# Transformer block with conditioning: weights on a second queue and a reordered opening, an f32r output projection, two projections moved between fc1 products, freed buffers as staging

## The chip, the cores and the metric

The kernel runs on the 8 cores of one Trainium2 chip. All run the same program on 8 sequences each, with all weights on every core, and don't talk to each other. The metric is device time in microseconds of the slowest core. TensorE is PE in the profile (its weight loads PEld), VectorE is DVE, ScalarE is ACT, GpSimd is POOL and SyncE is SP.

## The reference

One block on x (64 sequences, 64 tokens, 288 channels) with conditioning vectors (64 x 288), in float32:

```python
ada = silu(c) @ W_ada + b_ada
shift_msa, scale_msa, gate_msa, shift_mlp, scale_mlp, gate_mlp = split(ada, 6)
h = layernorm(x) * (1 + scale_msa) + shift_msa
qkv = h @ W_qkv + b_qkv                       # 16 heads of 18
attn = softmax(q * 18**-0.5 @ k.T)            # within a sequence
x = x + gate_msa * ((attn @ v) @ W_proj + b_proj)
h = layernorm(x) * (1 + scale_mlp) + shift_mlp
x = x + gate_mlp * (gelu(h @ W_fc1 + b_fc1) @ W_fc2 + b_fc2)     # hidden 1152
```

## The kernel before

A core has 512 tokens in four tiles of 128 (NT = 4); two tiles (two sequences each) make a half of 256 tokens. The engines run lists written out by hand, each in its own order, tied by semaphores. No engine overtakes within its list, so an instruction that waits holds all that follow.

**Split products.** The products with W_qkv, W_fc1 and W_fc2 run in f32r, a reduced format. Each operand is an upper part (rounded to f32r) and a lower part (the rest), and a product is the sum of upper times upper, lower times upper and upper times lower. The 288 input channels are blocks A and B of 128 and a rest R of 32, whose parts lie as copies in one block of 128 rows. So there are seven passes (`PASSES`, L54; `FIRST_PASSES`, L56, orders them otherwise for the first q and k products). ScalarE writes upper parts (`split_hi` L352, `t1_hi` L374, `t2_hi` L411), POOL the lower parts of weights (L323 to L336), VectorE those of tokens (`t1_lo` L590, `t2_lo` L687) and the rests of W_qkv (`rest_lo` L495). The output projection is the exception: it is a plain f32 product of three matmuls (`project` L947) with `ot`, copied from PSUM by `take_ot` (L405).

**Opening.** SP issues cond, the first half of x, and, after a row of constants was written, the bias and `w_ada_first` (L257 to L261), then W_qk in three, the second half of x, W_v, the late conditioning weights, W_fc1 in three and W_proj. PE runs 28 warm matmuls without a use (L978, `WARM_UP`), then the first conditioning products (L995), 2 more warm ones, the transposes of the result (L1000), the transposes of the normalised tokens (L1003), 5 warm ones, and `q_and_k(0, [0, 1, 2])` (L1006), whose last pass R needs `t1_lo(0, 2)` and `rest_lo`. VectorE computes the statistics and three Newton steps for 1/sqrt (L504 to L538, begun by a shift and a subtraction on the bits), normalises (L568) and applies scale and shift for blocks A and B (`modulate`, L578); ScalarE does that for the rest (`modulate_rest`, L364). POOL fills constants with memsets meanwhile (L304 to L319).

**Middle.** PE alternates q and k products of the second half, scores, transposes of probabilities, weighing of values (`weigh_values`) and transposes of outputs (`transpose_outputs`, two halves with `ident` and `fold`). For tile p, VectorE does `softmax(p, b)` (maximum L600, subtraction L607), `outputs(p)` (L645) and `add_attention(t)` (L650, gate and residual), ScalarE the exponentials and the copies out of PSUM. Between these, ScalarE's list has the splits of W_fc1 and W_fc2. After `add_attention(1)` come the statistics of the second norm, `ln2(0)`, `ln2(1)`, `outputs(3)` and `t2_lo(0)`. PE then runs fc1 chunk by chunk (9 chunks of 128 channels, `up`), fc2 (`down`) for tiles 0 and 1, and the same for the second half. Here `project(2)` stands between the transposes of the second norm (L1045) and `project(3)` behind the first two fc1 chunks (L1050).

**PSUM.** Three banks are used in turn in the order of `RING_ORDER` (L64): who claims a bank waits for the reader of its use three places before.

**SP behind the opening.** fc2's weights come in three loads into the buffers of W_qk and W_v once these are split (L271 to L274). Then it stores the late conditioning rows to DRAM (`store_ada`) and loads them back spread over the tokens (`spread_ada`: gate_a, mod_b, gate_b, six DMAs, L291 to L294) into `ada_space`.

## Time and profile before

| | us |
|---|---|
| median of 3 runs | 103.92 (102.81 to 104.11) |
| profiled execution, its time | 102.23 |
| its span, slowest core (core 5) | 100.2 |
| spans of the other cores | 98.3 to 98.9 |
| PE busy, core 5 | 91.9 (92%) |
| DVE busy | 60.5 (60%) |
| ACT busy | 52.0 (52%) |
| POOL busy | 33.2 (33%) |

How to read it: times in the trace count from the start of a core's span. A busy share is an average over stages with different limits, and idle time matters only on the chain of work that ended last. A line number is that of the kernel before. In a row of the timeline, "x38" is the number of merged instructions, and the bracket says how long the engine was idle before and for whom it waited.

### The profile page before, as it was taken

To read this page: it belongs to the slowest core of one execution; us is meant where nothing else is said; L and a number is where in the kernel's file an instruction comes from. 1 tells how busy PE (TensorE), PEld (TensorE's weight loads), DVE (VectorE), ACT (ScalarE), POOL (GpSimd) and SP (SyncE) were. 2 spreads that over 40 slices of the span, in tenths; PEclk is the share of its full clock that TensorE was granted. 3 is DMA by queue.
4 is the path that set the end of the run, shared out by engine and by line. 5 is a ranking of instruction groups with operands and counts; after the bars stand their busy time and mean duration, and the time that the engine had idled before them with its cause. 6 is when DMAs were issued, how large, how long until landed. Compare 5 with 4: busy or idle time off the path is not lost.

```text
span 100.2 us, 2424 instructions; the slowest of 8 cores (98.3 to 100.2 us)
## 1 busy us (share of the span) xinstructions
PE 91.9 (92%) x963; PEld 77.5 (77%) x963; DVE 60.5 (60%) x196; ACT 52.0 (52%) x108; POOL 33.2 (33%) x36
## 2 busy tenths in 40 slices
PE   4996997999999999999999779979999999999960
PEld 1342766999789999978859664858999999999950
DVE  5178477984993523087678892566998714553320
ACT  5000479359648797955651850563982305994000
POOL 6991093800000947999500000032785000000000
PEclk9999999999999999999999975999999999999999
DMA  0989999999961499993000000000000111000001
GB/s 17 161 218 271 353 254 239 222 275 401 357 218 41 74 216 155 228 217 68 0 7 0 0 0 0 0 7 0 0 3 0 37 29 59 0 0 0 29 30 59
DMA packets 5134, 10.62 MB, mean 106 GB/s; under 512 B 672, under 2 KB 2754, under 8 KB 5028
## 3 DMA queue, kind: packets, MB, share of 16 engines
q1 hardware_dynamic: 5060, 10.48, 40.1%
q8 instruction: 7, 0.11, 0.5%
q14 instruction: 3, 0.02, 0.1%
q0 software_dynamic: 64, 0.01, 0.1%
HBM read 9.86 MB, written 0.63 MB: 105 GB/s over the span
## 4 chain that ended last, share of the span: by engine, by line
PE 72%; DVE 12%; DMA 7%; ACT 3%; issue 2%; SPq 0%; DVEq 0%
PE ring L972 14%; PE ring L869 13%; PE ring L846 11%; PE ring L953 9%; PE score L910 8%; DMA ada_space<-in_w_ada_first 7%; PE pt L919 3%; PE ring L879 3%; PE score L814 2%; PE pv L931 2%; PE ring L888 2%; PE pv L995 2%; ACT pt L370 1%; DVE ring L654 1%; DVE x L656 1%
## 5 line engine op out<-in xcount | busy, mean ns | idle before, releaser
L869 PE MATMUL ring<-tok,wfc 128*128 128x256 f32 x126 | 15.4, 281 | 0.1
L869 PEld LDWEIGHTS ring<-tok,wfc 128*128 128x128 f32 x126 | 14.9, 188 | 0.7 <-issue 0.6
L846 PE MATMUL ring<-tok,wqkv 128*128 128x256 f32 x112 | 14.7, 284 | 0.7 <-ACT tok L377 0.5
L846 PEld LDWEIGHTS ring<-tok,wqkv 128*128 128x128 f32 x112 | 13.4, 188 | 2.2 <-issue 1.0
L972 PE MATMUL ring<-wfc,g_hi 128*128 128x288 f32 x72 | 14.4, 294 | 0.0
L341 POOL TENSOR_TENSOR g_lo<-g,g_hi 128x256 fp32r<-128x256 f32 x9 | 6.9, 770 | 20.9 <-ACT g_hi L428 20.7
L336 POOL TENSOR_TENSOR wfc<-fc_stage,wfc 128x1152 fp32r<-128x1152 f32 (+1 forms) x3 | 7.9, 2648 | 14.7 <-ACT wfc L355 14.7
L423 ACT ACTIVATE g<-ring,bfc 128x256 f32<-128x256 f32 x18 | 8.3, 464 | 8.1 <-PE ring L869 7.8
L972 PEld LDWEIGHTS ring<-wfc,g_hi 128*128 128x128 f32 x72 | 11.5, 188 | 0.0
L972 PE MATMUL ring<-wfc,g_lo 128*128 128x288 f32 x36 | 10.6, 294 | 0.0
L953 PE MATMUL ring<-wproj,ot 126*128 126x288 f32 (+1 forms) x24 | 8.9, 500 | 0.6 <-DVE x L656 0.6
L895 PE MATMUL score<-warm 128*128 128x512 bf16 x28 | 7.6, 438 | 1.5 <-DVE warm L707 1.5
L910 PE MATMUL score<-qkt 18*64 18x64 f32 x256 | 8.8, 220 | 0.0
L910 PEld LDWEIGHTS score<-qkt 18*64 18x64 f32 x256 | 7.8, 133 | 1.1 <-issue 0.5
L396 ACT ACTIVATE probs<-probs 128x512 f32<-128x512 f32 x8 | 5.0, 629 | 6.3 <-DVE probs L607 6.3
L428 ACT ACTIVATE g_hi<-g 128x256 fp32r<-128x256 f32 x18 | 7.5, 418 | 0.6
L953 PEld LDWEIGHTS ring<-wproj,ot 126*128 126x128 f32 (+1 forms) x24 | 4.6, 222 | 3.5 <-issue 1.9
L895 PEld LDWEIGHTS score<-warm 128*128 128x128 bf16 x28 | 3.0, 111 | 5.5 <-issue 1.8
L600 DVE TENSOR_REDUCE row_max<-score 128x8 f32<-128x512 f32 x8 | 5.5, 688 | 2.1 <-PE score L910 1.8
L972 PEld LDWEIGHTS ring<-wfc,g_lo 128*128 128x128 f32 x36 | 6.7, 187 | 0.0
L607 DVE TENSOR_TENSOR probs<-score,row_max 128x512 f32<-128x512 f32 x8 | 5.5, 692 | 1.9 <-PE pt L919 1.6
L795 DVE TENSOR_TENSOR g_lo<-g,g_hi 128x256 fp32r<-128x256 f32 x9 | 3.8, 425 | 4.5 <-ACT g_hi L428 4.5
(135 smaller groups left out, 153.6 us busy)
## 6 DMA issues: line engine op xcount, KB each, us to landing
fc_stage<-in_w_fc SPq DMA_DIRECT2D x3, 576.0 KB, 18.3
ada_space<-in_w_ada_late SPq DMA_DIRECT2D x1, 1296.0 KB
ada_space<-ada_scratch SPq DMA_DIRECT2D x4, 288.0 KB, 9.8
ada_space<-ada_scratch SPq DMA_DIRECT2D x2, 576.0 KB, 10.4
qk_stage<-in_w_qk SPq DMA_DIRECT2D x3, 288.0 KB, 8.4
qk_stage<-in_w_fc SPq DMA_DIRECT2D x2, 432.0 KB, 13.5
ada_space<-in_w_ada_first SPq DMA_DIRECT2D x1, 648.0 KB
x_sb<-in_x SPq DMA_DIRECT2D x2, 288.0 KB, 7.0
```

Of the source, the lines that this page charges most:

```text
L336: pool.tensor_tensor(lo, raw, hi, ALU.subtract).then_inc(s_w_lo, 1)
L341: pool.tensor_tensor(g_lo[:, c, :], g32[:, c % 2, :], g_hi[:, c, :], ALU.subtract).then_inc(s_g_lo[0], 1)
L423: nc.scalar.activation(g32[:, c % 2, :], bank("fc1", g_, c)[:, 0:HT], ACT.Gelu_apprx_tanh, bias=bfc1[:, c:c + 1]).then_inc(s_gelu, 1)
L428: nc.scalar.activation(g_hi[:, c, :], g32[:, c % 2, :], ACT.Copy).then_inc(s_g_hi, 1)
L600: v.tensor_reduce(row_max[:, b, :], score[b][:, :].rearrange("p (n k) -> p n k", k=L), AXIS_X, ALU.max).then_inc(s_max, 1)
L607: v.tensor_tensor(probs[:, 4 * b:4 * b + 4, :].rearrange("p c (s k) -> p c s k", s=2), score[b][:, :].rearrange("p (c s k) -> p c s k", s= ...
L846: last = mm(places[n][:, which * HT:(which + 1) * HT], wqkv[:, of_w, cols(which * GROUPS + chunks[n])], tok[:, of_tok, half(g_)], start=k ...
L869: last = mm(to[:, 0:HT], wfc1[:, of_w, cols(n)], tok[:, of_tok, half(g_)], start=k == 0, stop=k == len(PASSES) - 1)
L895: mm(place[:, :], warm[:, 0:P], warm[:, :], start=True, stop=True)
L910: last = mm(score[b][odd * L:(odd + 1) * L, at:at + L], qkt[rows, c, 0, seq], qkt[rows, c, 1, seq], start=True, stop=True)
L953: last = mm(to[:, 0:C], ot[0:rows, t % 2, n, :], wproj[0:rows, n, :], start=n == 0, stop=n == 2)
L972: last = mm(to[:, 0:C], a[:, c, cols(t % TH)], wfc2[:, w, c, :], start=False, stop=c == FC - 1 and a is g_lo)
```

## The change

- **Two queues.** `w_ada_first` is issued by ScalarE as its first instruction; SP issues x first and cond second.
- **Opening.** 19 warm matmuls instead of 28. The two conditioning results have a bank each, and ScalarE copies the first when its products are done. `modulate_rest` runs in two halves, the first ahead of `t1_hi(0, 0)`, the second behind `t1_hi(0, 1)`. VectorE modulates blocks A and B before both `t1_lo`. The shift before 1/sqrt is folded into one operation with a factor of -0.5. Three small operations (`low_row_masks`) are new ahead of the statistics.
- **Projection.** It is one in f32r with seven passes. `take_ot` writes upper parts, VectorE's new `ot_lo` (two operations a tile) the lower ones; W_proj is split by ScalarE (a new entry ahead of W_fc1's), POOL, and for its rest `proj_rest_lo` on VectorE behind `softmax(1, 1)`. The last two heads' outputs are written as three copies (`outputs_rest`).
- **Order.** `project(2)` and `project(3)` stand behind fc1 chunks 1 and 2. In the lists of PE, ScalarE and VectorE several entries of tiles 0 to 3 are exchanged. Warm matmuls (two, twice) stand around `transpose_outputs(2)` and `weigh_values(3)`. `ot_bank` of tile 2 is a bank of its own.
- **Staging.** W_fc1's first block is loaded into the space of `w_ada_first` when that was read, W_proj into W_v's buffer; the third fc2 load waits for W_proj's split, and `mod_b` for the split of fc1's first block.

```diff
-WARM_UP, WARM_UP_ROWS, WARM_UP_LAST = 28, 2, 5
+WARM_UP, WARM_UP_ROWS, WARM_UP_LAST, WARM_GAP = 19, 2, 5, 2
...
-              + [("v", 2), ("ot", 0), ("pr", 0), ("ot", 1), ("pr", 1), ("v", 3), ("ot", 2), ("pr", 2)]
-              + [("fc1", 0, c) for c in range(2)] + [("pr", 3)]
-              + [("fc1", 0, c) for c in range(2, FC)] + [("fc2", 0), ("fc2", 1)]
+              + [("v", 2), ("ot", 0), ("pr", 0), ("ot", 1), ("pr", 1), ("v", 3)]
+              + [("fc1", 0, c) for c in range(2)] + [("pr", 2), ("fc1", 0, 2), ("pr", 3)]
+              + [("fc1", 0, c) for c in range(3, FC)] + [("fc2", 0), ("fc2", 1)]
...
+        fc1_stage = [ada_space[:, 0:FF], fc1_late[:, 0, :], fc1_late[:, 1, :]]
+        proj_stage = v_stage[:, :, :]
...
+            sp.dma_start(x_sb[:, 0:TH, :], x[:, 0:TH, :]).then_inc(s_x[0], 16)
             sp.dma_start(cond_t[0:KADA, :, :], cond).then_inc(s_cond, 16)
-            load_x(0)
             sp.wait_ge(s_one_row, 2)
             sp.dma_start(wada_first[KADA:KADA + 1, 2, :], b_ada[0:2 * C].unsqueeze(0)).then_inc(s_ada_first, 16)
-            sp.dma_start(wada_first[0:KADA, :, :], w_ada_first).then_inc(s_ada_first, 16)
...
-            for n in range(3):
-                sp.dma_start(fc1_stage[:, n, :], w_fc1[n]).then_inc(s_fc1_ld[n], 16)
-            sp.dma_start(wproj[:, :, :], w_proj).then_inc(s_proj_ld, 16)
+            for n in (1, 2, 0):
+                if n == 0:
+                    sp.wait_ge(s_mod_mm, 2)
+                sp.dma_start(fc1_stage[n], w_fc1[n]).then_inc(s_fc1_ld[n], 16)
+            sp.wait_ge(s_w_lo, 4)
+            sp.wait_ge(s_qkv_lo, 2)
+            sp.dma_start(proj_stage[:, :, :], w_proj).then_inc(s_proj_ld, 16)
             for n, chunks in enumerate(fc2_groups):
-                sp.wait_ge(s_w_lo, 2 if n < 2 else 4)
-                sp.wait_ge(s_qkv_lo, 1 if n < 2 else 2)
+                if n == 2:
+                    sp.wait_ge(s_w_lo, 5)
+                    sp.wait_ge(s_proj_lo, 1)
                 sp.dma_start(fc2_stage[n], w_fc2[:, chunks, :]).then_inc(s_fc2_ld[n], 16)
...
+            sp.wait_ge(s_w_lo, len(QKV_LOWS) + 2)
             spread_ada(mod_b, C, s_mod_b)
...
         def _(act):
+            act.dma_start(wada_first[0:KADA, :, :], w_ada_first).then_inc(s_ada_first, 16)
...
             split_hi(0, QK_SPLIT - 1)
+            modulate_rest(0, 2)
             t1_hi(0, 0)
-            modulate_rest()
             t1_hi(0, 1)
+            modulate_rest(2, SH)
...
             take_qk(1, 0)
-            split_hi(QKV_SPLIT, QKV_SPLIT + 1)
+            split_hi(PROJ_SPLIT, PROJ_SPLIT + 1)
...
-            split_hi(QKV_SPLIT + 1, QKV_SPLIT + 2)
+            split_hi(FC1_FIRST, FC1_FIRST + 1)
...
-            split_hi(QKV_SPLIT + 2, FC1_SPLIT)
+            split_hi(FC1_FIRST + 1, FC1_FIRST + 2)
             take_qk(1, 3)
             take_pt(1, 1)
-            split_hi(FC1_SPLIT, FC1_SPLIT + 1)
+            split_hi(FC1_FIRST + 2, FC1_SPLIT)
+            split_hi(FC2_SPLIT, FC2_SPLIT + 1)
...
             exp(2, 1)
+            take_ot(1)
             take_pt(2, 0)
             take_pt(2, 1)
-            take_ot(1)
...
-                v.tensor_scalar(shifted[:, ts], var_eps[:, ts].bitcast(I32), 1, None, ALU.logical_shift_right).then_inc(step, 1)
-                dve.wait_ge(step, k + 2)
-                v.tensor_scalar(rstd[:, ts].bitcast(I32), shifted[:, ts], -1.0, float(RSQRT_SEED), ALU.mult, ALU.add).then_inc(step, 1)
+                v.tensor_scalar(rstd[:, ts].bitcast(I32), var_eps[:, ts].bitcast(I32), -0.5, float(RSQRT_SEED), ALU.mult, ALU.add).then_inc(step, 1)
...
+            def ot_lo(p):
+
+                dve.wait_ge(s_ot_hi, p + 1)
+                hi, raw = ot[:, p % 2, :, :], ot_bank(p)
+                v.tensor_tensor(hi[:, A_LO:R:2, :], raw[:, 0:2 * P].rearrange("p (a b) -> p a b", a=2), hi[:, A_HI:B_LO:2, :],
+                                ALU.subtract).then_inc(s_ot_lo, 1)
+                v.scalar_tensor_tensor(hi[:, R, :], hi[:, R, :], lo_rows[:, 0:1], raw[:, 2 * P:3 * P], ALU.mult, ALU.add).then_inc(s_ot_lo, 1)
...
             softmax(1, 1)
+            proj_rest_lo()
             outputs(0)
+            ot_lo(0)
             outputs(1)
             softmax(2, 0)
+            softmax(2, 1)
             add_attention(0)
-            softmax(2, 1)
+            ot_lo(1)
...
             outputs(3)
             t2_lo(0)
+            ot_lo(2)
+            ot_lo(3)
...
-                for n, rows in enumerate(PROJ_ROWS):
-                    last = mm(to[:, 0:C], ot[0:rows, t % 2, n, :], wproj[0:rows, n, :], start=n == 0, stop=n == 2)
+                waits = {(A_HI, A_HI): (s_ot_hi, t + 1), (A_HI, A_LO): (s_ot_lo, 2 * t + 1), (R, R): (s_ot_lo, 2 * t + 2)}
+                for k, (of_w, of_o) in enumerate(FIRST_PASSES):
+                    if (of_w, of_o) in waits:
+                        pe.wait_ge(*waits[of_w, of_o])
+                    last = mm(to[:, 0:C], ot[:, t % 2, of_o, :], wproj[:, of_w, :], start=k == 0, stop=k == len(PASSES) - 1)
...
             values(2)
+            weigh_values(1)
             transpose_outputs(0)
-            weigh_values(1)
             scores(2, 0)
             project(0)
             scores(2, 1)
+            transpose_outputs(1)
             transpose_probs(2, 0)
-            transpose_outputs(1)
             scores(3, 0)
             transpose_probs(2, 1)
+            project(1)
             scores(3, 1)
-            project(1)
             weigh_values(2)
             values(3)
             transpose_probs(3, 0)
             transpose_probs(3, 1)
+            pe.wait_ge(s_sub, 2 * NT)
+            keep_warm(score[0], WARM_GAP)
             transpose_outputs(2)
             weigh_values(3)
+            keep_warm(score[0], WARM_GAP)
             transpose_second_norm(0)
-            project(2)
             transpose_second_norm(1)
             transpose_outputs(3)
             pe.wait_ge(s_w_lo, len(QKV_LOWS) + FC1_SPLIT - QKV_SPLIT)
             up(0, 0, 2)
+            project(2)
+            up(0, 2, 3)
             project(3)
-            up(0, 2, FC)
+            up(0, 3, FC)
```

## Rows read from the trace of the kernel before

**Rows 1.** The page, part 4: the chain that ended last, by engine.
```profile
PE 72%; DVE 12%; DMA 7%; ACT 3%; issue 2%; SPq 0%; DVEq 0%
```

**Rows 2.** All cores: span, mean granted TensorE clock.
```profile
core 1: 98.9 us, clock 1.000
...
core 5: 100.2 us, clock 0.981
```

**Rows 3.** Timeline, core 5, 0 to 18 us (start, duration, engine, line, operation).
```profile
0.75 1.28 ACT L346 ACT_TABLE_LOAD   x1 [0.75 <-PEq L1107]
...
2.50 0.33 SPq L261 DMA_DIRECT2D ada_space<-in_w_ada_first  x1
...
5.59 0.82 DVE L502 BATCH_NORM_STATS2 stats<-x_sb 128x6 f32<-128x288 f32 x2 [2.25 <-DMA x_sb<-in_x]
...
9.83 1.51 PE L995 MATMUL pv<-ada_space,cond_t 96*32 96x128 f32 x36 [0.78 <-DMA ada_space<-in_w_ada_first]
...
12.75 0.43 DVE L585 TENSOR_TENSOR score<-score,mod_t 128x256 f32<-128x256 f32 x1 [0.21 <-PE score L814]
...
13.96 1.26 ACT L370 ACTIVATE pt<-pt,mod_t 128x64 f32<-128x64 f32 x4
...
15.38 0.72 ACT L355 ACTIVATE wqkv<-qk_stage 128x576 fp32r<-128x576 f32 x1
...
17.45 0.74 PE L846 MATMUL ring<-tok,wqkv 128*128 128x256 f32 x4 [0.24 <-DVE tok L594]
```

**Rows 4.** The page, part 2: GB/s moved in the 40 slices (2.5 us each).
```profile
GB/s 17 161 218 271 353 254 239 222 275 401 357 218 41 74 216 155 228 217 68 0 7 0 0 0 0 0 7 0 0 3 0 37 29 59 0 0 0 29 30 59
```

**Rows 5.** VectorE's and POOL's timelines, core 0 (L574 is the same on core 5).
```profile
4.15 0.82 DVE L502 BATCH_NORM_STATS2 stats<-x_sb 128x6 f32<-128x288 f32 x2 [0.82 <-DMA x_sb<-in_x]
...
5.29 1.91 DVE L518 TENSOR_SCALAR var_eps<-moments 128x2 f32<-128x2 f32 x1
...
10.45 0.37 DVE L574 TENSOR_SCALAR h<-x_sb,moments,rstd 128x96 f32<-128x96 f32 x1
...
5.05 2.12 POOL L315 MEMSET v<- 128x2432 f32 x1
```

**Rows 6.** Timeline of PE, core 1, from 17.5 us.
```profile
17.94 4.59 PE L846 MATMUL ring<-tok,wqkv 128*128 128x256 f32 x38 [0.24 <-DVE tok L594]
```

**Rows 7.** Timeline of PE, core 5: a values product and a projection.
```profile
39.88 1.19 PE L879 MATMUL ring<-wqkv,tok 128*128 128x288 f32 x7
...
43.70 1.92 PE L953 MATMUL ring<-wproj,ot 126*128 126x288 f32 x6
```

**Rows 8.** Timeline of ScalarE, core 5: a split of W_fc1, and `take_ot(0)`.
```profile
38.58 1.16 ACT L355 ACTIVATE wfc<-fc_stage 128x1152 fp32r<-128x1152 f32 x1
...
42.70 0.49 ACT L409 ACTIVATE ot<-ring 128x384 f32<-128x384 f32 x1
```

**Rows 9.** Timeline of VectorE, core 5: a maximum, and the statistics after `add_attention(1)`.
```profile
43.82 0.69 DVE L600 TENSOR_REDUCE row_max<-score 128x8 f32<-128x512 f32 x1
...
53.60 0.46 DVE L502 BATCH_NORM_STATS2 stats<-x 128x6 f32<-128x288 f32 x1
```

**Rows 10.** Timeline, core 4: those statistics, the first fc1 and fc2 products.
```profile
54.19 0.46 DVE L502 BATCH_NORM_STATS2 stats<-x 128x6 f32<-128x288 f32 x1
...
62.68 2.05 PE L869 MATMUL ring<-tok,wfc 128*128 128x256 f32 x14
...
72.82 0.29 PE L967 MATMUL ring<-bfc,ones 128*128 128x288 f32 x1
```

**Rows 11.** The instructions of `ada_scratch`, core 5: durations in ns, times to landing.
```profile
L286 SPq DMA_DIRECT2D ada_space<-ada_scratch x6: 591/628/1072, 31.7 to 35.3; - x6
...
DMA to landing us min/median/max: 5.4/10.4/12.0
```

**Rows 12.** Busy time by stretch, core 5 (PE, PEld, DVE, ACT, POOL, clock, DMA, GB/s).
```profile
58.80:63.00 4.20, 4.20 (x13) 2.56 (x14) 1.95 (x7) 0.30 (x3) 0.00 (x0) 0.59 0.00 0
```

## What I expect and why

> **What bounds the kernel now.** I read the page first, for its chain: 72% of it is PE, so what counts is where PE waits and how much it is given [rows 1]. The view of all cores says which core sets the time: core 5 with 100.2 us and a granted clock of 0.981, while the others lie between 98.3 and 98.9 us; core 1, never throttled, is among the slowest of these [rows 2]. So one sum must hold for core 5 and for core 1. The profiled execution took 102.23 us around a span of 100.2, 2.0 outside it; the median of the runs is 103.92, 1.7 above the profiled one. I work out differences in the profiled trace and take them from 103.92.
>
> Three stretches matter. In the opening PE does nothing useful until 9.83, when the first conditioning weights have landed, and is continuously fed only from 17.45, when the R pass of the first q and k products may start [rows 3]. From there to about 54 us PE has nearly no gaps. Then VectorE's second layer norm holds it, and from the first fc1 products on it is full again to the last fc2 product.
>
> **The opening, the landing.** `w_ada_first` moves from fourth place on SP (issued 2.50) to the head of ScalarE's queue, which begins at 0.75 [rows 3]. That is 1.75 earlier. It landed at 9.58, so at 7.8 if the transfer keeps its length, and L995 would start at 8.05 instead of 9.83. Bytes allow it: x, cond and these weights are about 1.0 MB, and the slices of 2.5 us show 161, 218 and 271 GB/s from 2.5 on, so they had moved 0.99 MB by 7.5 us and 1.55 MB by 9.6 [rows 4]; a third of that was the q and k weights, issued right behind. The Trainium skill (DMA: Bandwidth & Descriptors, Issuing engines are not separate DMA queues) says that a second issuing engine saves only the time to initiate, all running on the same 16 DMA engines. By that rule nothing but the 1.75 us is to be had, which is what the row gives me too; a second queue that takes bandwidth from x is a rival below.
>
> From the start of L995 to the first modulation at 12.75 there are 2.92 us (products, two warm matmuls, two transposes, copies) [rows 3], so the weights allow it at 10.97. The cut from 28 to 19 warm matmuls doesn't bind: at the fast rate nine of them are some 2 us, and the old 28 ended before or at the landing.
>
> **The opening, the norm.** On core 0 x had landed at 4.15, 1.4 us before core 5, and yet both ended the normalisation at 10.82. The reason stands in core 0's rows: `var_eps` (L518), a tiny operation, took 1.91 us and ended at 7.20, just after POOL's memset of v2 ended at 7.17; the last normalisation (L574) has the same start and length on both cores [rows 5]. VectorE waited for POOL. The memset stays, so an earlier x gives nothing, and since `var_eps` can start 1.14 after x (4.15 to 5.29) x is free to land up to 6.0. What does give is the removed shift, 0.26 us: normalisation ends at 10.55, two copies follow (0.45 us), modulation starts at 11.0. Both branches meet at 11.0, 1.75 earlier than 12.75. The three operations of `low_row_masks` lie in VectorE's wait for x.
>
> From modulation to the R pass: four modulations of 0.42 now run without t1_lo between them, so `t1_hi(0,1)` starts 1.7 behind the first. Behind it stand 0.27 for t1_hi itself and half of `modulate_rest` (0.63 of 1.26), and then the 2.07 us from the split at 15.38 to 17.45, in which nothing changes [rows 3]. Sum 11.0 + 1.7 + 0.9 + 2.07 = 15.7. Core 5 gains 1.8; core 1, whose R pass was at 17.94 [rows 6] because its weights landed later, gains 2.2, since the norm is the common floor. I take 2.1 for the slowest core. Upper end 2.4; lower end 0.4, from the rivals.
>
> **Projection in f32r.** A projection was 6 recorded f32 passes in 1.86 us of PE (1.92 with the drain); seven f32r passes of the same width, like a values product (1.19 with the drain, started every 0.13), take 0.93 [rows 7]. Four times 0.93 gives 3.7 us of PE time back, but two of the four lie where PE waits. The price is elsewhere:
> - ScalarE: one split more (w_proj, 864 wide, about 0.9). It takes the slot of the first fc1 split, and all fc1 splits slide back, so one of 1.16 us now stands between `take_pt(1,1)` and `take_ot(0)` [rows 8]. PE's earlier product gives it no slack there. `take_ot(0)` starts at 43.76 instead of 42.70 and ends at 44.25 (all times here in core 5's old clock, before the opening's gain is taken off).
> - VectorE: `ot_lo`, two operations on 256 and 128 columns out of PSUM, 0.7 us by the kin of L585 (0.43 for 256 columns out of PSUM [rows 3]); four times 2.8 us. Were it free the middle would gain 0.7 twice, the lower bound below. `proj_rest_lo` (0.5) falls into an idle stretch of 4 us. `outputs_rest` writes three copies, +0.15.
> - Order: VectorE waits for `take_ot(0)` before `outputs(1)`. From 44.28: ot_lo 0.7, outputs(1) 1.2, softmax(2,0) and (2,1) 2.84, attention 0.96, ot_lo(1) 0.7, softmax(3,0) 1.42, sums 0.4, softmax(3,1) 1.42, attention 0.96, sums 0.46 (a softmax is two operations like the 0.69 of L600 [rows 9]), waits 0.1: 55.4. This point was 54.06 [rows 9], so it comes 1.3 later. PE's work in those 11 us adds up to some 9.5 us; it is no longer the bound.
>
> Then the second norm: minus 0.2 (shift), plus 0.15; h(1) at 61.1. `outputs(3)` 1.2 and the transposes of `ot` 0.6 stand before fc1: first fc1 product at 62.9. Before, an unthrottled core started it 8.49 after its statistics (core 4: 54.19 to 62.68), that is 62.1 here. So 0.8 lost. From there to the first fc2 product it was 10.14 [rows 10]: nine chunks, one projection and its wait. Now nine chunks of 0.85 (7.7) and two short projections (1.9), no wait: 9.5. 0.6 won. The middle is +0.2, nearly nothing: the bounds are -0.3, if copy and subtraction overlap better, and +1.3, if fc1 gains nothing.
>
> **Staging.** Proj and fc2 loads wait for freed buffers; they land around 28 to 33 and are wanted at 29 and later. But SP now stands behind `proj_rest_lo` (34.4 in new time), and behind it are the third fc2 load, four stores and `gate_a`. The stores cost 0.42 each and about 2 us to land, so gate_a is issued from 36.9 to 38.4, two spreads of 0.6 to 1.1. The six spreads took 5.4 to 12.0 us to land, median 10.4, with five others in flight [rows 11]. The two of gate_a now go ahead of the other four, with only the third fc2 load beside them, so I take the shortest: there at 43.8; attention(0) wants it at 47.2. Hidden, with 3 us of cover. POOL ends its subtractions 2 us later, long before they are read.
>
> **The clock.** On core 5 the clock fell to 1.2 GHz from 58.8 to 62.2 (0.59 granted over 58.8 to 63.0 [rows 12]) and cost 1.9: its statistics came 0.6 earlier than core 4's [rows 9, 10], and it ended 1.3 later, core 4's span being core 1's 98.9. It fell after a stretch in which PE waited for VectorE. The change puts 4 warm matmuls (0.9 us) in there, but takes project(2) (1.86) out, and 62.9 - 55.6 still holds only some 3.9 us of PE work. I therefore expect a fall on some core as now, in the first fc1 products. Cost unchanged, 0.
>
> **Sum.** 103.92 - 2.1 + 0.2 = 102.0.
>
> **Rivals.**
> 1. The warm matmuls do hold the clock on all cores. For it: one core of eight fell, so it is near the edge. Against: PE's share of that stretch gets smaller. Then another 1.9 off: 100.1.
> 2. x and `w_ada_first` share the DMA engines and x lands late. x went first and alone, and still landed only at 5.59 on core 5 [rows 3]. The Trainium skill (same page, Queues, rings and completion order) has each DMA engine alternate between queues packet by packet. If x lands at 7.1 instead of by 6.0, the norm and the R pass come 1.1 later: gain 1.0, time 103.1. The same time results if the table load of 1.28 stays ahead of the DMA issue on ScalarE [rows 3].
> 3. Falls of the clock on more places, for instance in the first q and k products since less warm work stands before: +1.9, time 103.9.
> 4. Slower: `gate_a` late. At 12.0 us to landing it comes at 50.4 in new time, 3.2 after attention(0) wants it, and all of VectorE waits: 102.0 + 3.2 = 105.2. It decides from a landing of about 9 us on; above the old time from 11.
>
> **Chances.** Forecast 0.42 (its own range 101.0 to 103.0), rival 1 0.25, rival 2 0.15, rival 3 0.10, rival 4 0.08. A measurement here tells about 2% from no change, that is 101.84 and 106.0. Faster: 0.19 of the forecast, rival 1 (0.25) and 0.04 of the others: 0.48. Slower by more than 2% needs rival 4 together with a fall of the clock: 0.05. Same: 0.47. Range 99.7 (rival 1 with the upper bound of the opening) to 104.0 (rival 3).
>
> **What will show it.** Right: L995 near 8.1, first modulation near 11.0 on every core, R pass 15.6; `take_ot(0)` behind an fc1 split with VectorE idle before the first `ot_lo`; fc2 issued about 9.5 after fc1. Wrong: `bn_stats` after 6; a DMA named as what `attention(0)` waits for; a granted clock of 1.000 on all cores (rival 1), or below 0.97 on several.

## The result, and the profile after

The changed kernel took 107.55 us (median of 4 runs, 106.92 to 107.81) beside 103.45 us (4 runs, 102.81 to 104.11) of the kernel before: ratio 1.042, 95% interval 1.030 to 1.054. It is slower by 4%. I forecast 102.0, range 99.7 to 104.0. Here and below medians are over all executions and ratios over those in which no die was disturbed; for e1 to e4, e9, e14 and e15 there are too few of these for a ratio.

The profiled execution took 106.92 us. Its cores (span, mean granted TensorE clock), to be read beside [rows 2]:

```profile
core 0: 101.4 us, clock 0.924
core 1: 104.4 us, clock 0.910
core 2: 103.7 us, clock 0.908
core 3: 105.0 us, clock 0.919
core 4: 100.9 us, clock 0.943
core 5: 104.4 us, clock 0.918
core 6: 102.5 us, clock 0.967
core 7: 102.1 us, clock 0.916
```

No core keeps 2.4 GHz throughout; before, one of eight lost it. Below, a fall is a stretch in which the granted clock drops to 1.2 GHz. Cores 0 and 4 are 3 to 4 us shorter than cores 1, 3 and 5. What they have in common is the thread of this study. The page of core 3, part 2 (the clock and the rate of the transfers in 40 slices of 2.6 us):

```profile
PEclk9999985999999999999955559999998899999997
...
GB/s 24 268 224 286 300 247 205 258 340 194 267 92 0 0 6 136 50 131 141 166 242 218 13 0 0 0 6 0 3 0 0 0 62 28 29 0 0 9 47 56
```

The clock falls twice, at the end of the opening and in the middle. More bytes move in the first 8 us than before (268 and 224 GB/s in slices 2 and 3, before 161 and 218 [rows 4]). The opening of core 3, timeline (start, duration, engine, line, operation, idle time before it and what ended it):

```profile
0.76 0.39 SPq L263 DMA_DIRECT2D x_sb<-in_x  x1
0.76 0.40 ACTq L356 DMA_DIRECT2D ada_space<-in_w_ada_first  x1
...
8.86 0.82 DVE L518 BATCH_NORM_STATS2 stats<-x_sb 128x6 f32<-128x288 f32 x2 [1.66 <-DMA x_sb<-in_x]
9.23 0.22 ACT L358 ACTIVATE cond_t<-cond_t 96x24 f32<-96x24 f32 x1 [6.75 <-DMA cond_t<-in_cond]
...
9.51 0.87 PE L1041 MATMUL pv<-ada_space,cond_t 96*32 96x128 f32 x24 [2.17 <-ACT cond_t L358]
...
12.06 2.76 POOL L338 TENSOR_TENSOR wqkv<-qk_stage,wqkv 128x576 fp32r<-128x576 f32 x2 [4.20 <-ACT wqkv L368]
12.17 1.35 DVE L586 TENSOR_SCALAR h<-x_sb,moments,rstd 128x256 f32<-128x256 f32 x1
...
13.72 1.25 DVE L586 TENSOR_SCALAR h<-x_sb,moments,rstd 128x256 f32<-128x256 f32 x1
...
13.95 0.30 PE L855 MATMUL score<-ident,h 128*128 128x128 f32 x1 [2.08 <-DVE h L587]
...
15.31 0.90 PE L855 MATMUL score<-ident,h 128*128 128x128 f32 x3 [1.06 <-DVE h L587]
...
15.93 0.43 DVE L598 TENSOR_TENSOR score<-score,mod_t 128x256 f32<-128x256 f32 x1 [0.50 <-PE score L855]
```

Three things differ from [rows 3, 5]. x, issued 0.45 us earlier than before, arrives later: statistics start at 6.47 to 8.86 on the eight cores instead of 4.13 to 6.11. cond, which had been there long before it was needed, is now what the conditioning products wait for on this core. And a normalisation of 256 columns takes 1.35 and 1.25 us while POOL's first subtraction (L338) runs. On core 4 both were over as POOL began, and the same instruction takes 0.41:

```profile
10.13 0.41 DVE L586 TENSOR_SCALAR h<-x_sb,moments,rstd 128x256 f32<-128x256 f32 x1
10.74 0.40 DVE L586 TENSOR_SCALAR h<-x_sb,moments,rstd 128x256 f32<-128x256 f32 x1
...
11.13 2.78 POOL L338 TENSOR_TENSOR wqkv<-qk_stage,wqkv 128x576 fp32r<-128x576 f32 x2 [3.25 <-ACT wqkv L368]
```

On core 0 they take 0.41 and 0.40 as well; the second had begun 0.16 us before POOL did. The six others have at least one stretched normalisation of 1.25 to 1.55 us, and exactly these six lose the clock in the opening. Small operations stretch too: on cores 2, 5 and 6 the one in front of the normalisation (L546, 128 x 2, else 0.16) takes 1.23 to 1.28. Busy time by stretch on core 3 (PE, PEld, DVE, ACT, POOL, granted clock, DMA, GB/s):

```profile
11.90:15.00 3.10, 0.30 (x1) 0.14 (x1) 3.03 (x6) 0.59 (x2) 2.62 (x2) 1.00 1.07 248
15.00:18.40 3.40, 3.09 (x11) 1.93 (x11) 2.71 (x9) 1.66 (x6) 0.00 (x0) 0.50 0.97 218
...
52.50:62.80 10.30, 10.30 (x115) 9.70 (x111) 6.92 (x20) 3.38 (x7) 2.46 (x2) 0.50 0.55 120
```

PE had 0.30 us of work in 3.1 us and was then granted 1.2 GHz. The second fall covers 10.3 us of the middle. VectorE's timeline on core 3 there, and PE's with the marks I use below:

```profile
47.69 0.43 DVE L663 TENSOR_TENSOR ot<-ring,ot 128x256 fp32r<-128x256 f32 x1 [5.62 <-ACT ot L422]
...
48.29 0.25 DVE L633 RECIPROCAL rden<-pv 128x16 f32<-128x16 f32 x1
...
49.48 0.69 DVE L613 TENSOR_REDUCE row_max<-score 128x8 f32<-128x512 f32 x1
...
52.14 0.46 DVE L681 TENSOR_TENSOR ring<-ring,ada_space 128x288 f32<-128x288 f32 x1
```

```profile
43.30 1.18 PE L920 MATMUL ring<-wqkv,tok 128*128 128x288 f32 x7
...
47.80 1.17 PE L999 MATMUL ring<-wproj,ot 128*128 128x288 f32 x7 [0.47 <-ACT ot L422]
...
51.61 0.66 PE L960 MATMUL pt<-ident,probs 128*128 128x128 f32 x4 [0.85 <-ACT probs L409]
...
68.92 1.85 PE L910 MATMUL ring<-tok,wfc 128*128 128x256 f32 x14
70.61 1.09 PE L999 MATMUL ring<-wproj,ot 128*128 128x288 f32 x7
71.54 0.99 PE L910 MATMUL ring<-tok,wfc 128*128 128x256 f32 x7
...
78.25 0.29 PE L1013 MATMUL ring<-bfc,ones 128*128 128x288 f32 x1
```

I cut every profiled execution at three marks of PE: V, the start of `values(2)` (end of the opening's influence); F, the first fc1 product; D, the first fc2 product. All are starts in us:

| | V | V to F | F to D | D to end |
|---|---|---|---|---|
| before, core 3 (no fall) | 40.14 | 22.21 | 10.32 | 26.1 |
| before, core 5 (one fall, middle) | 39.88 | 23.85 | 10.33 | 26.1 |
| after, core 3 (opening and middle) | 43.30 | 25.62 | 9.33 | 26.7 |
| after, core 0 (fall in the middle) | 39.12 | 26.32 | 9.34 | 26.6 |
| after, core 6 (fall in the opening) | 44.12 | 23.00 | 9.33 | 26.1 |

Core 3 against itself: 3.2 us lost before V, 3.4 between V and F, 1.0 won up to D, 0.6 lost behind it, together the 6.2 us of the two spans (98.8, 105.0). Without a fall, V to F is 23.0, and F to D is 9.34. Of the 3.2 before V, 2.9 are there already at the first modulation, which stood at 13.00 on core 3 before:

```profile
13.00 0.43 DVE L585 TENSOR_TENSOR score<-score,mod_t 128x256 f32<-128x256 f32 x1 [0.21 <-PE score L814]
```

From there to V core 3 takes 27.37 us, exactly as core 0, which kept its clock (before: 27.14). On the five cores whose fall in the opening lasts 6.8 us instead of 3.4 it takes 28.1 to 28.5. So on core 3 the late norm is nearly the whole of the opening's loss; on the others the fall adds 0.8 to 1.1 us.

### The profile page after: what moved, and what is told of

Same layout as the page of the kernel before. It is cut to its first block, busy times and chain, and to the rows that moved or that the text cites. A ratio compares the mean times of both kernels' runs of the same rounds, so it can differ in the third digit from the quotient of the medians.

```text
span 105.0 us, 2434 instructions; the slowest of 8 cores (100.9 to 105.0 us)
## 1 busy us (share of the span) xinstructions
PE 92.4 (88%) x962; PEld 81.8 (78%) x962; DVE 67.7 (65%) x203; ACT 53.0 (50%) x109; POOL 34.4 (33%) x37
## 4 chain that ended last, share of the span: by engine, by line
PE 63%; DVE 17%; DMA 8%; ACT 6%; issue 2%; DVEq 0%
PE ring L1018 14%; PE ring L910 14%; PE ring L887 11%; DMA x_sb<-in_x 8%; PE score L951 7%; PE ring L999 3%; PE pt L960 3%; ACT wfc L368 3%; DVE h L586 2%; PE ring L936 2%; PE ring L920 2%; PE score L855 2%; PE ring L929 1%; DVE o_sb L655 1%; DVE row_max L613 1%
## 5 line engine op out<-in xcount | busy, mean ns | idle before, releaser
L1018 PE MATMUL ring<-wfc,g_hi 128*128 128x288 f32 x72 | 14.9, 301 | 0.0
L1018 PEld LDWEIGHTS ring<-wfc,g_hi 128*128 128x128 f32 x72 | 12.0, 196 | 0.0
L951 PE MATMUL score<-qkt 18*64 18x64 f32 x256 | 10.2, 240 | 0.0
L951 PEld LDWEIGHTS score<-qkt 18*64 18x64 f32 x256 | 9.1, 151 | 1.1 <-issue 0.9
L936 PE MATMUL score<-warm 128*128 128x512 bf16 x23 | 7.1, 463 | 1.5 <-DVE warm L734 1.5
L729 DVE TENSOR_TENSOR ring<-ring,ada_space 128x144 f32<-128x144 f32 x8 | 2.1, 311 | 7.1 <-PE ring L1018 7.1
L855 PE MATMUL score<-ident,h 128*128 128x128 f32 x16 | 3.2, 320 | 3.7 <-DVE h L587 3.1
L960 PE MATMUL pt<-ident,probs 128*128 128x128 f32 x32 | 5.6, 309 | 0.8 <-ACT probs L409 0.8
L394 ACT ACTIVATE qkt<-ring 128x512 f32<-128x512 f32 x8 | 4.8, 596 | 3.1 <-PE ring L887 3.1
```

The costliest lines, as they stand in the source:

```text
L855: return nc.tensor.transpose(to[:, at:at + P], h[:, t % TH, cols(n)], ident[:, :])
L936: mm(place[:, :], warm[:, 0:P], warm[:, :], start=True, stop=True)
L951: last = mm(score[b][odd * L:(odd + 1) * L, at:at + L], qkt[rows, c, 0, seq], qkt[rows, c, 1, seq], start=True, stop=True)
L960: last = nc.tensor.transpose(pt_ps[b][:, cols(n)], probs[:, 4 * b + n, :], ident[:, :])
L1018: last = mm(to[:, 0:C], a[:, c, cols(t % TH)], wfc2[:, w, c, :], start=False, stop=c == FC - 1 and a is g_lo)
```

## The experiments

Theories. A: the second queue makes x and cond late. P: VectorE and POOL hold each other up in the opening. B: in the middle VectorE's order (`ot_lo(0)` ahead of `outputs(1)`) delays the softmaxes, PE idles and loses the clock (B1), or the cheaper projection alone does that (B2). C: 19 warm-up matmuls are too few. Unless said otherwise an edit is made to the changed kernel. Times of the kernel before in the same four sets: 103.94 (e1 to e4), 103.36 (e5 to e8), 102.81 (e9 to e12), 103.04 (e13 to e15). What a kernel's median cannot decide I argue from single cores of one profiled execution.

**e1, the first loads in their old order on SP.**

```diff
+ sp.dma_start(cond_t...)        # ahead of x
  sp.dma_start(x_sb[:, 0:TH, :]...)
  ...
+ sp.dma_start(wada_first[0:KADA, :, :], w_ada_first)...   # behind the bias row
- act.dma_start(wada_first[0:KADA, :, :], w_ada_first)...
```

> The changed kernel, but the first loads are issued as before: all by SP, cond ahead of x, the bias row and then w_ada_first. Theory A (the load on ScalarE's queue shares the DMA engines with x and cond, and both come late): x is back at 4.1 to 6.1 us on every core, silu at 2.6, w_ada_first's products start at 9.5 to 9.9, the normalise instructions of VectorE are over before GpSimd's first subtraction (about 0.41 us each, not 1.25 to 1.55), the first modulation starts at about 12.5 on all cores. It gives back about 1.5 to 2 us: 105.5 us. Theory B (the middle and its clock falls carry most of the loss): at most 1 us comes back, over 106.5, and the granted clock still falls at 47 to 64 us on most cores. Theory C (the shorter warm-up of 19 matmuls loses the clock of the opening): TensorE now waits from 7 or 8 to 9.5 us for w_ada_first, the clock still falls at 12 to 20 us, and the time is still above 106.5.

Measured: 104.09 us (103.88 to 104.44), 3.5 less than the changed kernel. Core 1, timeline:

```profile
2.77 0.22 ACT L358 ACTIVATE cond_t<-cond_t 96x24 f32<-96x24 f32 x1 [0.74 <-DMA cond_t<-in_cond]
...
5.35 0.82 DVE L518 BATCH_NORM_STATS2 stats<-x_sb 128x6 f32<-128x288 f32 x2 [1.26 <-DMA x_sb<-in_x]
9.27 0.41 DVE L586 TENSOR_SCALAR h<-x_sb,moments,rstd 128x256 f32<-128x256 f32 x1
...
9.63 0.86 PE L1041 MATMUL pv<-ada_space,cond_t 96*32 96x128 f32 x24 [2.31 <-DMA ada_space<-in_w_ada_first]
```

x starts the statistics at 4.52 to 6.49, the norm is unstretched on all cores. It gives more than I expected of A: V is at 39.6 to 41.4 instead of 39.1 to 44.1, although three of eight cores still lose the clock in the opening (at 11.3 to 11.9 us; PE had waited for w_ada_first until 10.1 to 10.3). Five lose it in the middle.

An early x does not bring an early norm, though. On five of the eight cores the last of the three new small operations (`low_row_masks`), which takes 0.50 us on the other three, lasts until POOL's memsets end at 7.18 (core 0):

```profile
3.58 3.62 DVE L760 TENSOR_SCALAR lo_rows<-lo_rows 128x2 f32<-128x2 f32 x1
```

The statistics stand behind it in VectorE's list. On these five the normalisation starts at 9.73 to 9.80 instead of 9.27.

**e2, cond ahead of x** on SP, `w_ada_first` still on ScalarE's queue.

> The changed kernel with one exchange: cond is issued ahead of x on SP's queue; w_ada_first stays on ScalarE's queue. Theory A in its first form (what is issued later waits behind what is issued earlier): cond lands by 4 us, the products start when w_ada_first is there, near 8 us, 0.5 to 1.5 us earlier than in the changed kernel; x stays at 6.5 to 8.9 us, so the normalise instructions still run beside GpSimd's subtraction at 1.25 to 1.55 us and the first modulation does not come earlier than 14 us on most cores: 106.5 to 107.5 us. Theory A in its second form (the two queues share the engines whatever the order): cond is still not there before 6 us, and nothing changes.

Measured: 107.58 us (107.49 to 108.4): no change. silu starts at 5.02 to 7.08 instead of 6.80 to 9.23, so neither form of A holds as written: going first helps cond, but alone on SP (e1) it was at 2.5 to 3.0. x stays late (7.03 to 9.26); the products start at 7.40 to 8.81. On four cores the normalisation looks unstretched at 0.41, but only because POOL had held the small operations ahead of it: on core 0 it starts 5.4 us behind the statistics, in e10 3.3 behind. Earlier weights are worth nothing while x is late.

**e3, 28 warm-up matmuls.**

```diff
- WARM_UP, ... = 19, 2, 5, 2
+ WARM_UP, ... = 28, 2, 5, 2
```

> The changed kernel with 28 warm-up matmuls instead of 19 ahead of the modulation's products. Theory C (the shorter warm-up loses the clock of the opening): no fall of the granted clock before 21 us on any core, and 1 to 2 us less, 106 us. Theory A (the clock falls since TensorE waits for the late normalise between the products and its transposes): the warm-up now ends at 9 to 10 us, the falls at 12 to 20 us stay on several cores, and the time stays within 1 us of 107.5.

Measured: 105.91 us (105.03 to 106.24), 1.6 less. No core falls in the opening; seven of eight fall in the middle. C is borne out in effect, but the edit does two things: the products start later (8.92 to 10.29), so ScalarE's splits and POOL's subtractions do too, and the normalisations take 0.41 on seven cores. On core 5 one takes 1.34, and the clock holds there all the same, so the longer warm-up has a part of its own. e10 separates the two.

**e4, e1 and e3 together.**

> Both edits together: first loads issued by SP alone in the order of before, and 28 warm-up matmuls. Theory A and C together: the opening is that of the kernel before except for the shorter norm chain and the order of the modulation, the granted clock is 1.0 up to 40 us on all cores, the R pass of the first products at 17 to 17.5 us; what is left against the kernel before (103.5) is the middle: theory B (a middle that thins TensorE's work and loses the clock at 47 to 64 us) says 105 us or more, with falls in the middle on most cores; if the middle costs nothing by itself, 103.0.

Measured: 105.09 us (104.1 to 105.62). No fall in the opening, and now all eight cores fall in the middle, at 45.6 to 51.3 us, V to F 24.45 to 26.33. So the opening of before does not save this middle: theory B. Core 4 by stretch (columns as above):

```profile
42.15:46.70 4.55, 4.08 (x82) 3.68 (x79) 2.26 (x7) 2.96 (x6) 4.26 (x3) 1.00 0.95 170
46.70:57.00 10.30, 9.98 (x109) 8.95 (x109) 6.36 (x13) 3.94 (x7) 4.80 (x3) 0.50 0.58 136
```

**e5, the order of the middle** (on e4).

```diff
  outputs(0)            # VectorE
+ outputs(1)
  ot_lo(0)
- outputs(1)
  ...
+ take_v(2)             # ScalarE, ahead of the first fc2 split and bfc2
+ take_ot(0)
```

> The kernel of e4 (opening of before, 28 warm-up matmuls) with VectorE's order in the middle changed: outputs(1) ahead of ot_lo(0), and ScalarE takes ot(0) ahead of the first fc2 split and bfc2. In e4 VectorE waited 5.62 us at ot_lo(0) for ot, and softmax(2,0) began at 46.15 us on core 4 where it began at 44.40 before. Theory B1 (this wait delays the chain of softmaxes, TensorE's work of 42 to 50 us is spread thinner, and so the clock falls at 45 to 51 us): softmax(2,0) starts by 44.6, the granted clock stays at 1.0 on most cores, fc1 starts at 62 to 63 us instead of 64.9 to 67.0, and the time is 102.0 us or less. Theory B2 (it is the thinner projection, 0.93 us of matmuls in place of 1.86, that loses the clock, whatever VectorE's order): the clock still falls at 45 to 51 us on most cores and the time is 104 or more, at most 1 us below e4's 105.1.

Measured: 102.06 us (101.86 to 103.14), ratio to before 0.985, interval 0.969 to 1.000; 3.0 less than e4. VectorE on core 4:

```profile
41.75 0.26 DVE L633 RECIPROCAL rden<-pv 128x16 f32<-128x16 f32 x1 [3.52 <-PE pv L972]
...
42.98 0.42 DVE L663 TENSOR_TENSOR ot<-ring,ot 128x256 fp32r<-128x256 f32 x1
...
43.58 0.68 DVE L613 TENSOR_REDUCE row_max<-score 128x8 f32<-128x512 f32 x1
```

softmax(2,0) starts at 43.58; in e4 it was 46.15. Core 4 keeps its clock, and PE is without a gap where it had been lost:

```profile
41.60:46.20 4.60, 4.60 (x87) 4.20 (x84) 3.53 (x9) 4.18 (x8) 4.31 (x3) 1.00 1.00 224
```

Seven of eight cores keep it, with V to F at 21.5 to 22.4. Over the four executions of each, 1 to 5 cores have a mean granted clock below 0.985, in e4 5 to 8. B2 alone falls: the cheap projection is the same in both. The one core that falls, core 7, is the one on which the attention waits longest for `gate_a`, the transfer of my rival 4:

```profile
49.78 0.47 DVE L681 TENSOR_TENSOR ring<-ring,ada_space 128x288 f32<-128x288 f32 x1 [1.69 <-DMA ada_space<-ada_scratch]
```

On cores 0 and 3 it waits 1.08 and 0.50. PE then waits 1.22 us for `ot_lo(1)` behind it, until 51.12, and the fall begins at 50.98.

**e6, ten extra matmuls** ahead of PE's waits in the middle of e4 (two in each of `transpose_outputs(0)` and `(1)`, three in each of `project(0)` and `(1)`), order unchanged.

> The kernel of e4 with its order left as it is, but TensorE runs extra matmuls of the warm-up's kind ahead of its waits in the middle: two before each of transpose_outputs(0) and (1), three before each of project(0) and (1), ten in all. They compute nothing that is used. Theory B1 and B2 both say that what costs is the fall of the granted clock: the falls at 45 to 51 us vanish, the chain of VectorE stays 1.7 us late, fc1 starts at 62.5 to 63.5 us, and the time is 102 to 103 us. A theory in which the clock has no part (the waits alone cost the time) says that ten matmuls more on the busiest engine make it slower: 106 us or more.

Measured: 103.47 us (103.08 to 105.49), ratio to before 1.007 (1.001 to 1.013), 1.6 less than e4. Busier by ten useless matmuls and faster: the clock has a part of its own. But it holds only to 59.6 us; four cores fall between 59.6 and 64.0, and without a fall V to F is 23.64 instead of 23.0.

**e7, e5 and e6 together**, and **e8, e7 with `w_ada_first` issued third on SP**, ahead of SP's wait for the zeroed rows.

> Both edits of e5 and e6 together. If the order alone keeps the clock (B1), the ten matmuls add nothing but their 2 us of TensorE, most of it in waits: the time is that of e5, 102.0, or up to 0.5 us more. If the thinner projection loses it (B2), this kernel is the first without falls in the middle and beats e5 by 2 us: 101.5 us, below the kernel before.

> The kernel of e7 with w_ada_first issued by SP third, right behind cond and x and ahead of SP's wait for the zeroed rows (only the bias row needs that wait). Theory A (what made x and cond late was a second queue beside SP's, not the earlier issue): x stays at 4 to 6.2 us, silu stays early, the load is issued some 0.9 us earlier than before and the products start at about 9.0 instead of 9.4 to 10.3 where the 28 warm-up matmuls are over by then; at most 0.7 us less than e7. The rival (any earlier w_ada_first takes the DMA engines from x): x comes 1 us or more later, and the time is no better than e7's.

Measured: e7 103.04 us (102.12 to 103.27; ratio 0.991, 0.984 to 0.998), e8 102.35 (102.27 to 103.11; ratio 0.987, 0.976 to 0.997). In e7 the ten matmuls cost 1.5 us of V to F (23.37 for 21.84) and three cores fall at 60 us, where e5 had none: filling is a poor substitute for order. In e8 x is not late (4.1 to 5.5), but the products start at 9.03 to 10.54, since the 28 warm-up matmuls still run.

**e9, the order of e5 on the changed kernel**, its opening kept.

> The changed kernel with its own opening (two queues, 19 warm-up matmuls), and only the edit of e5 in the middle: outputs(1) ahead of ot_lo(0) on VectorE, take_ot(0) ahead of the first fc2 split and bfc2 on ScalarE. Theory (two separate losses, the opening 2.5 to 3 us by e1 and e4, the middle 3 us by e5 against e4): the middle's 3 us come back, the opening's falls at 12 to 20 us stay on most cores, and the time is 104.5 to 105 us. Rival (one loss: what is late in the opening is what loses the clock in the middle, and e5 was only possible with the opening of before): the falls of the middle stay on most cores and the time is 106.5 or more.

Measured: 104.00 us (102.68 to 104.45), 3.5 less than the changed kernel. Six cores fall in the opening, as before the edit; V to F is 21.5 without a fall in it. The losses are two. On cores 2, 3, 6 and 7 PE stops for 1.3 to 2.0 us inside `scores(3, 1)`, and exactly these fall at 54.6 to 56.7 (see e11). Core 1, with x at 6.71 and an unstretched norm, spans 96.4 us.

**e10, POOL waits for the norm.**

```diff
  for done, (n, raw, hi, lo) in enumerate(QKV_LOWS):
+     if done == 0:
+         pool.wait_ge(s_xhat, TH)
```

> The changed kernel with one wait more: GpSimd begins its first subtraction of the q and k weights only when VectorE has normalised both tiles. Theory P (the two engines hold each other up where their work overlaps): the normalise instructions take 0.41 us on all cores instead of 1.25 to 1.55 on six, the last normalise ends about 2 us earlier there, the first modulation is at 11.8 to 13.8 us instead of 13.7 to 15.9, the subtractions end by 16.5 us, in time for the first products; 1 to 1.5 us less than the changed kernel, 106.2 us. Rival (they only looked slow, as they would in any opening with late x): the durations stay above 1 us, and so does the time, 107.5.

Measured: 105.12 us (104.35 to 105.64; ratio to before 1.022, 1.015 to 1.028), 2.4 less than the changed kernel, by one wait more. Core 3, where x is late (8.25) as it was:

```profile
11.56 0.41 DVE L588 TENSOR_SCALAR h<-x_sb,moments,rstd 128x256 f32<-128x256 f32 x1
...
12.17 0.40 DVE L588 TENSOR_SCALAR h<-x_sb,moments,rstd 128x256 f32<-128x256 f32 x1
...
12.99 1.31 POOL L340 TENSOR_TENSOR wqkv<-qk_stage,wqkv 128x576 fp32r<-128x576 f32 x1 [5.13 <-DVE h L589]
13.38 0.43 DVE L600 TENSOR_TENSOR score<-score,mod_t 128x256 f32<-128x256 f32 x1 [0.35 <-PE score L857]
```

The first modulation is at 13.38 instead of 15.93, and no core falls in the opening although the warm-up is still 19. Median V is 39.85, where the changed kernel had 42.99. Cores without any fall span 97.9 to 99.4 us.

**e11, one queue, early issue, mended order, 24 warm-up matmuls** (e5's middle; `w_ada_first` third on SP as in e8).

> A combination: the kernel of e5 (order of the middle mended, one queue), with w_ada_first issued by SP third, behind cond and x, and 24 warm-up matmuls instead of 28, since in e5 and e8 the warm-up still ran until 9.0 to 10.5 us and the products waited for it. Theory: products start at 9.0 to 9.6 us on all cores instead of 9.2 to 11.0, the R pass of the first products comes 0.7 us earlier than in e5, no fall of the clock before 45 us: 101.4 us. Rival (without the last four matmuls the clock is lost at 11 to 18 us, as in e1 on three cores): 103 us.

Measured: 101.11 us (100.39 to 102.4), ratio to before 0.982 (0.978 to 0.986). The fastest kernel of the study: 1.8% below the kernel before, and by the medians some 6% below the changed one. Products start at 8.73 to 9.66 on seven cores (10.01 on the eighth, which also loses the clock in the opening); five cores have a fall later, at 52.9 to 61.5. Three of these (0, 2 and 6, at 52.9 to 53.7) follow a pause of PE that no engine ends. Core 6:

```profile
49.93 0.73 PE L951 MATMUL score<-qkt 18*64 18x64 f32 x17
52.31 0.68 PE L951 MATMUL score<-qkt 18*64 18x64 f32 x15 [1.65 <-issue]
```

"issue" means that the profile shows nothing that PE waited for. The pause lies inside `scores(3, 1)`, always at the same place in PE's list: of the 256 score products it comes before number 247 with 19 warm-up matmuls, 242 with 24 and 238 with 28, each time the same number of matmuls behind the first of the warm-up. The profile of the kernel before has none. Cores 1 and 7 pause for 0.8 us and keep the clock, with V to F at 22.6. In e9, e11, e13, e14 and e15 all 13 falls that begin between 52 and 57 us are on cores with it. A place fixed in the list points at the loading of PE's instructions: on the five cores of e11 a 16 KB transfer of the queue that the page calls "instruction" ends 1.4 to 1.7 us ahead of the pause's end. That is argued, no run tries it.

**e12, the kernel before with the two queues alone.**

```diff
+ load_x(0)
  sp.dma_start(cond_t[0:KADA, :, :], cond)...
- load_x(0)
  ...
- sp.dma_start(wada_first[0:KADA, :, :], w_ada_first)...
+ act.dma_start(wada_first[0:KADA, :, :], w_ada_first)...
```

> The kernel before with one part of the change alone: x ahead of cond on SP's queue, and w_ada_first issued by ScalarE's queue at the start. Its warm-up stays at 28 matmuls and its middle is untouched. Theory A (the second queue makes x and cond late): stats start at 6.5 to 8.9 us, silu at 6.8 or later, the first products of q and k start 1 to 1.5 us later, and the time is 104 to 105 us. The step of the forecast that it tests (w_ada_first at 7.8 us, x not later than 6.0): products at 9.0 as soon as the warm-up is over, norm unchanged, 102.8 us.

Measured: 103.51 us (102.77 to 107.36), ratio 1.005 (1.001 to 1.010). x and cond are as late as in the changed kernel (core 1):

```profile
8.50 0.82 DVE L502 BATCH_NORM_STATS2 stats<-x_sb 128x6 f32<-128x288 f32 x2 [5.16 <-DMA x_sb<-in_x]
...
9.30 0.22 ACT L346 ACTIVATE cond_t<-cond_t 96x24 f32<-96x24 f32 x1 [6.82 <-DMA cond_t<-in_cond]
```

That is theory A's cause without the rest of the change (the exchange of x and cond, which is in it too, does not matter: in e2 cond goes first and x is as late). Its price is small: the norm, at 10.09 to 12.01, meets POOL's subtraction on one core only (core 5, 1.50 us once), and 28 warm-up matmuls cover the wait. Four cores fall at 51.4 to 51.8 us in this profile, against one before. That does not show that the queue costs the untouched middle anything: over all executions 1 to 6 cores have a mean clock below 0.985 in e12, and 0 to 5 in the kernel before of the same set.

**e13, e10 and e9 together; e14, the same with 24 warm-up matmuls; e15, e10 with VectorE's half of the new order only.**

> The changed kernel, its opening with two queues kept, with the two mends together: GpSimd's first subtraction waits for the normalise of both tiles (e10), and the order of the middle (e9). If the two losses are the whole (2.4 us of e10 and 3.5 of e9 add up): 101.6 us. If what they gave back overlaps, since both work through the clock: 102.5 to 103.

> The kernel of e13 with 24 warm-up matmuls instead of 19. If the two-queue opening is worth something against one queue, this one beats e11 (101.1 us; same warm-up, same middle): 100.5 us. If the late x (6.5 to 8.9 us instead of 4 to 6.2) takes back what the earlier w_ada_first gives, it is at e11's time or up to 1.5 us above it: 101.1 to 102.6. Against e13 the five matmuls cost nothing where cond is awaited until 7.6 to 9 us, and gain only if e13 still loses the clock in the opening on some core.

> The kernel of e10 with only VectorE's half of the mended middle: outputs(1) ahead of ot_lo(0), while ScalarE's order stays as in the changed kernel (take_ot(0) behind the first fc2 split, bfc2 and take_v(2)). If the wait in front of outputs(1) was what carried the loss, nearly all of it comes back: softmax(2,0) still waits for ot_lo(0), which comes 0.7 to 1.3 us later than in e13, so 102.5 us, at most 1 us above e13. If it is ScalarE's late take_ot(0): 104.5 us, near e10's 105.1.

Measured: e13 104.18 us (14 executions, 101.61 to 104.86), ratio 0.993 (0.988 to 0.998). The four executions behind the ratio have a median of 102.0, which is 5.5 below the changed kernel, where e10's 2.4 and e9's 3.5 add up to 5.9; so the gains add up but for half a microsecond, and the 104.18 says little. e14 102.58, e15 104.90; neither median decides anything to a microsecond. The cores without a fall say more. V to F, median over them: 23.0 in e10, 22.3 in e15 (four cores, 22.0 to 23.0), 21.5 in e14. VectorE's order alone carries about half of the 1.5 us on these few cores, ScalarE's earlier `take_ot(0)` the rest. With 19 matmuls two cores of e13 still fall in the opening at 13.3, with 24 none of e14. And e14 against e11 compares two queues with one at the same warm-up and middle (e14 has e10's wait besides): V median 40.05 against 39.38. The second queue loses 0.7 us here.

## Why the prediction was wrong

**Opening, forecast 2.1 us won; measured 3.2 lost on core 3 (V 43.30 for 40.14).** The step that failed first is "x is free to land up to 6.0" together with the sentence that a second queue had 1.75 us to give and nothing to take. The weights did come near 7.8: products started at 7.29 and 7.52 us on cores 7 and 2, and at 7.40 and 7.87 on two cores of e2. But x came at 6.5 to 8.9, and cond was used at 6.8 to 9.2. That was rival 2, to which I gave 0.15; I had x at 7.1 in it, and no cond at all. The rule of the Trainium skill that I quoted for the forecast (DMA: Bandwidth & Descriptors, Issuing engines are not separate DMA queues: a second engine saves only the time to initiate) stands beside rows in which it cost x 2.0 us (median start of the statistics 7.6 for 5.6); its other rule (same page, Queues, rings and completion order), that a DMA engine alternates between queues, is the one that e12 agrees with: x starts the statistics at 6.57 to 8.50 there.

On the two cores whose norm was not stretched, core 0 and core 4, V came 0.7 and 1.1 us earlier than before. That is rival 2's gain of 1.0. My 4.7 us from first modulation to R pass were right too: core 0 took 4.65 (11.75 to 16.40). Even an x on time would not have brought my norm. I let the operations of `low_row_masks` "lie in VectorE's wait for x" at no cost; in e1 and e4 the third of them waits for POOL's memsets on most cores, and the norm ends there at 11.03 instead of my 10.55, later than the 10.82 of core 5 before.

**What no rival had: VectorE beside POOL.** I read in [rows 5] that VectorE's small operation waited for POOL's memset, took this as a fixed floor, and did not ask what the norm would meet if it moved: the next work of POOL. Splits became earlier, the norm later, and they met. The stretch adds about 1 us per instruction; e10 shows that it and what follows is worth 2.4 us. The operation held until 7.20 in e1 is the same trap, ahead of the statistics. The Trainium skill (SBUF — State Buffer, Who interferes with whom) states that `tensor_scalar` can hold or wait for the port pair shared with GpSimd, and that the loser blocks fully. The trace agrees: 1.35 and 1.25 beside L338, 0.41 without, and on core 3 the two end at 13.52 and 14.97, 0.15 us behind the two subtractions (13.37 and 14.82).

**Middle, V to F, forecast 0.8 lost.** Without a fall it is 23.00 for 22.21: 0.79 lost, for the reason given, `ot_lo(0)` waiting 5.62 us for `ot`, which now stands behind one split of W_fc1 more. **F to D, forecast 9.5**: measured 9.34. A projection is 0.93 apart (70.61 to 71.54 above). `gate_a` was hidden in the changed kernel: on core 3 `add_attention(0)` at 52.14 waits for nothing, and rival 4 is out. But that was luck in part. I had `gate_a` issued from 36.9 on, there at 43.8 with 3 us of cover. It was issued from 38.8 to 45.0 and landed at 44.5 to 51.9, with 0.6 us of cover on core 1; the attention was late as well. Where e5 brings the attention forward, it does wait.

**The clock, forecast cost 0.** This is the second failed step, worth 2.6 us on core 3 and 3.3 on core 0. I wrote "a fall on some core as now". Seven of eight cores fell in the middle, at 47.5 to 54.3 and not at 58.8, and V to F went from 23.0 to 24.6 to 26.3, up to 3.3 us more. I had worked out that VectorE's chain came 1.3 us late and that PE's work in those 11 us was down to 9.5, and drew from it only that PE "is no longer the bound". The same figure said that PE would idle inside that stretch, where no warm matmuls stand; on core 3 it waits 0.47 and 0.85 us there, and the fall begins at 52.52. e4 and e5 show the link: with that wait eight cores of eight fall in the profile, without it one. I also took the one core as the rule, from a single profile. In 56 executions of the kernel before 2.2 cores on average have a mean clock below 0.985, in six of the changed one 7.3. Rival 3 had the mechanism and a price of 1.9 once; on core 3 falls came twice, the one in the opening almost free, the one in the middle at 2.6.

The sum for core 3: 3.2 + 3.4 - 1.0 + 0.6 = 6.2 us. The forecast's terms on the same path were -2.1, +0.8, -0.6 and 0.

**Open.** Why the falls of the middle come on different cores in each run is not settled; in the kernels with the mended order a late `gate_a` and the pause inside `scores(3, 1)` go before many of them. The 0.6 us behind D on core 3 lie where the page's clock row shows 8 instead of 9, at the first fc2 products. Only among cores 0 to 3 was a clock of 0.81 granted there. Cores 6 and 7 took 26.1 from D to the end, as before, cores 4 and 5 took 26.3 and 26.4, so at most 0.3 of the 0.6 can be the edit's.

## What to carry to other kernels

Before moving a load earlier, ask what else is in flight then, and read what each later arrival meets: on this kernel the second queue cost x 2.0 us, and the norm then met POOL. Where an engine's operation stretches beside another engine's, treat the pair as one resource in the plan; one wait that orders them was worth 2.4 us. A saving on TensorE that leaves it waiting for VectorE is not free: count falls of the granted clock per core, and mend the order before adding warm matmuls (e5 gave 3.0 us, e6's fill 1.6). When a chain comes forward, look again at the transfers that were only just in time.

## What the runs showed of the hardware, unexpected

- A 648 KB load on ScalarE's queue beside SP's moved the start of the statistics from 4.13-6.11 to 6.57-8.50 us and silu on core 1 to 9.30; only the order of x and cond on SP was changed besides (e12).
- VectorE's `tensor_scalar` of 256 columns between SBUF tensors took 0.41 us alone and 1.25 to 1.55 beside GpSimd's `tensor_tensor`. Even on core 7, where it started 0.06 us ahead of GpSimd's (9.78 and 9.84), it took 1.52. A `tensor_scalar` of 2 columns, else 0.17 us, lasted from 3.58 to 7.20 beside four memsets of GpSimd in a row (3.73 to 7.18, e1 core 0), and on other cores 0.50. `bn_stats` did not stretch by itself: before, the pair took 0.82 beside the same memset (core 5); in e1 it took up to 2.68 only behind the held operation.
- In e9, e11, e13, e14 and e15 PE paused 0.35 to 2.0 us on 21 of the 40 cores, for nothing that the profile shows, always the same number of instructions down its list, whatever the length of the warm-up (e11).
- TensorE with 0.30 us of work in 3.1 us was granted 1.2 GHz right behind (core 3), and in the middle with 4.08 us of work in 4.55 us (e4, core 4), though these were mostly products of 18 rows by 64 columns. The ten matmuls of e6 kept 2.4 GHz to 59.6 us.
